# VectorE adds a recurrent layer's input in SBUF, ScalarE takes the lambda scaling, GpSimd a product of the head norm; new orders, no loop

**Profiler page.** The page is one execution under the profiler, slowest core; times in us unless marked ns, Lnnn a source line. Parts: engine busy times, 40 slices in busy tenths (PEclk is TensorE's granted clock), DMA queues, the critical chain, the costliest instruction groups (busy, mean ns, idle before and its releaser), DMA issues. The chain is left out here.

```text
span 4584.3 us, 66231 instructions
## 1 busy us (share of the span) xinstructions
PE 4351.3 (95%) x17934; PEld 2782.0 (61%) x17934; DVE 4161.6 (91%) x6815; ACT 3026.4 (66%) x5435; POOL 2948.1 (64%) x3332
## 2 busy tenths in 40 slices
PE   3678999999999999999999999999999999999998
PEld 1345566666666666666666666666666666666655
DVE  6989999999999999999999999999999999998442
ACT  1456776667677667767766777676677767766553
POOL 3667777676676666667666676766667776675110
PEclk6779999999999999999999999999999999999999
DMA  2000000000000000000000000000000000000000
GB/s 96 10 10 10 10 15 10 10 11 19 11 15 15 7 13 11 19 11 15 15 2 19 11 19 11 15 15 2 19 11 19 11 15 15 1 19 6 5 5 10
DMA packets 44375, 64.20 MB, mean 14 GB/s; under 512 B 1952, under 2 KB 34848, under 8 KB 43552
## 3 DMA queue, kind: packets, MB, share of 16 engines
q1 hardware_dynamic: 43072, 55.87, 3.8%
q10 hardware_dynamic: 864, 3.35, 0.2%
HBM read 42.44 MB, written 16.78 MB: 13 GB/s over the span
## 5 line engine op out<-in xcount | busy, mean ns | idle before, releaser
L1064 PE MATMUL pz<-hs,wgru 128*128 128x512 f32 x1536 | 725.8, 595 | 0.0
L1064 PE MATMUL ph<-hs,wgru 128*128 128x512 f32 x1536 | 724.0, 594 | 0.0
L460 POOL TENSOR_TENSOR prod_g<-ve,qk 128x512 f32<-128x512 f32 x512 | 657.4, 1305 | 63.3 <-DVE qk L763 62.5
L639 ACT ACTIVATE mn<-tu,m_rs 128x256 f32<-128x256 f32 x1024 | 495.7, 564 | 301.0 <-POOL m_rs L429 300.9
L899 DVE TENSOR_TENSOR_SCAN gh<-ga,gh 128x512 f32<-128x512 f32 x512 | 608.6, 1205 | 24.5 <-issue 23.9
L812 DVE TENSOR_REDUCE wv<-prod 128x128 f32<-128x2048 f32 x256 | 583.7, 2280 | 3.9
L646 ACT ACTIVATE hs<-tu,cols 128x512 f32<-128x512 f32 x512 | 372.6, 784 | 322.2 <-PE tu L1094 320.5
L425 POOL TENSOR_TENSOR m_rs<-m_mv,consts 128x4 f32<-128x4 f32 x256 | 249.1, 973 | 521.0 <-DVE m_mv L914 519.9
L804 DVE TENSOR_TENSOR prod<-qk,kv 128x2048 f32<-128x2048 f32 x256 | 582.1, 2274 | 0.4
L421 POOL TENSOR_TENSOR r<-r,neg_half 128x16 f32<-128x16 f32 (+1 forms) x256 | 512.4, 2001 | 20.1
L419 POOL TENSOR_TENSOR r<-r,consts 128x1 f32<-128x1 f32 x128 | 157.2, 1228 | 537.6 <-ACT sq L567 537.6
(11 more groups left out here) (124 smaller groups left out, 9076.8 us busy)
## 6 DMA issues: line engine op xcount, KB each, us to landing
xa<-in_x SPq DMA_DIRECT2D x32, 512.0 KB, 4.0
xT<-in_xt SPq DMA_DIRECT2D x32, 512.0 KB, 3.6
out_x<-xf SPq DMA_DIRECT2D x32, 512.0 KB, 2.9
wgru<-in_wgru SPq DMA_DIRECT2D x1, 4096.0 KB, 24.0
ff<-in_ff ACTq DMA_DIRECT2D x2, 1024.0 KB, 12.3
w12f<-in_w12f ACTq DMA_DIRECT2D x1, 768.0 KB, 9.3
wqkv<-in_wqkv SPq DMA_DIRECT2D x1, 768.0 KB, 13.2
wfuse<-in_wfuse SPq DMA_DIRECT2D x1, 512.0 KB, 24.7
```

The lines of the kernel that those rows point to most:

```text
L460: nc.gpsimd.tensor_tensor(first_d[:, d], v_dh[:, d].unsqueeze(2).broadcast_to([P, 2, HD, H]), k_eh.unsqueeze(1).broadcast_to([P, 2, HD, H] ...
L639: nc.scalar.activation(mn[:, j], tu[j // 2][:, (j % 2) * D:(j % 2 + 1) * D], ACT.Identity, scale=m_rs[:, 0, j:j + 1], bias=m_rs[:, 1, j:j ...
L1064: last = nc.tensor.matmul(zh[z][:, :], wgru[:, v, z, i, c * P:(c + 1) * P], src[:, i], start=i == 0, stop=i == C - 1)
```

**Timings so far.**

| what | value |
|---|---|
| median of 3 runs | 4582.78 us (4581.51 to 4584.33) |
| the profiled execution's own time | 4586.19 us |
| span of the profile | 4584.3 us |
| TensorE matmul (PE) busy | 4351.3 us, 95% |
| VectorE (DVE) busy | 4161.6 us, 91% |
| ScalarE (ACT) busy | 3026.4 us, 66% |
| GpSimd (POOL) busy | 2948.1 us, 64% |
| mean granted TensorE clock | 0.977 |

**Computes.**

```python
# attention, per token, 16 heads of 16
kv1 = einsum('bshe,bshd->bsed', K1, V) * SCALE
kv2 = einsum('bshe,bshd->bsed', K2, V) * SCALE
w1 = einsum('bshe,bsed->bshd', Q1, kv1)
w2 = einsum('bshe,bsed->bshd', Q2, kv2)
attn = w1 - lmb * w2
attn = (1.0 - LAMBDA_INIT) * _rms(attn, g2)      # x * rsqrt(mean(x*x) + EPS) * g2
...
# the recurrent stack, once forward and once backward
for i in range(4):
    h_new = _mingru(h, Wz[i], bz[i], Wh[i], bh[i])
    if i > 0:
        h_new = h_new + h
    h = _layernorm(h_new, gamma, beta)
```

**Patch.**

- In the last two recurrent layers (units `v >= 4`, four per sequence) VectorE adds `hs` to `gh` in SBUF after the scan (`m_res`), and the transpose takes one term instead of two. Layer 1 still adds in PSUM.
- The scaling of the second half of `kv` by minus lambda moves from VectorE to ScalarE (`a_kv`).
- The head norm's two products change places: GpSimd multiplies `wv` by g2 (`a_wg`), and then VectorE multiplies by the inverse root (`a_at`), one VectorE product instead of two.
- All entries of `TIMES` are new, so all engines have new orders, and all rounds are written out.

```diff
+APART_FROM = PER_SEQ - 2 * DIRS
...
-    for t in range(-2, 2):
-        period(t)
-    with eng.Fori(2, NPAIR - 2) as t:
-        run_pieces(order, pieces, t, LAGS, enter)
-    for t in range(NPAIR - 2, NPAIR + 2):
+    for t in range(-2, NPAIR + 2):
         period(t)
...
+            def a_wg(s, j):
+                pool.wait_ge(A["w"].sem, A["w"].at(s, 2 * j + 1))
+                pool.wait_ge(A["at2"].sem, A["at2"].at(s, j - 1))
+                nc.gpsimd.tensor_tensor(at[:, :].rearrange("p (h d) -> p h d", d=HD),
+                                        wv[:, :].rearrange("p (h d) -> p h d", d=HD),
+                                        g2_row.unsqueeze(1).broadcast_to([P, H, HD]), ALU.mult)\
+                    .then_inc(A["wg"].sem, 1)
...
+            def a_kv(s, j):
+                act.wait_ge(A["kvr"].sem, A["kvr"].at(s, 2 * j + 1))
+                nc.scalar.activation(kv_lo, kv_lo, ACT.Copy, scale=neg_lam[:, 0:1]).then_inc(A["kv"].sem, 1)
...
-            def a_kv(s, j):
-
-                dve.wait_ge(A["kvr"].sem, A["kvr"].at(s, 2 * j + 1))
-                second = kv_de[:, :, HALF:]
-                nc.vector.tensor_scalar(second, second, neg_lam[:, 0:1], None, ALU.mult).then_inc(A["kv"].sem, 1)
...
+                if n == 0:
+                    dve.wait_ge(A["wg"].sem, A["wg"].at(s, j - 1))
...
-            def a_at1(s, j):
-
+            def a_at(s, j):
+
+                dve.wait_ge(A["wg"].sem, A["wg"].at(s, j))
                 dve.wait_ge(A["r2"].sem, A["r2"].at(s, j))
-                dve.wait_ge(A["at2"].sem, A["at2"].at(s, j - 1))
-                nc.vector.tensor_tensor(heads, wv[:, :].rearrange("p (h d) -> p h d", d=HD),
-                                        r2[:, :].unsqueeze(2).broadcast_to([P, H, HD]), ALU.mult)\
-                    .then_inc(A["at1"].sem, 1)
-
-            def a_at(s, j):
-                dve.wait_ge(A["at1"].sem, A["at1"].at(s, j))
-                nc.vector.tensor_tensor(heads, heads, g2_row.unsqueeze(1).broadcast_to([P, H, HD]), ALU.mult)\
+                nc.vector.tensor_tensor(heads, heads, r2[:, :].unsqueeze(2).broadcast_to([P, H, HD]), ALU.mult)\
                     .then_inc(A["at"].sem, 1)
...
+            def m_res(s, arg):
+                q, v = arg
+                if v < APART_FROM:
+                    return
+                dve.wait_ge(U[q]["scan"].sem, U[q]["scan"].at(s, C * v + C - 1))
+                nc.vector.tensor_tensor(gh[:, v % 2], gh[:, v % 2], hs[:, DIRS * q + v % DIRS], ALU.add)\
+                    .then_inc(U[q]["res"].sem, 1)
...
-                pe.wait_ge(U[q]["scan"].sem, U[q]["scan"].at(s, C * v + C - 1))
-                terms = (gh[:, v % 2], hs[:, DIRS * q + v % DIRS])[:1 if v < DIRS else 2]
+                if v < APART_FROM:
+                    pe.wait_ge(U[q]["scan"].sem, U[q]["scan"].at(s, C * v + C - 1))
+                else:
+                    pe.wait_ge(U[q]["res"].sem, U[q]["res"].at(s, v - APART_FROM))
+                terms = (gh[:, v % 2], hs[:, DIRS * q + v % DIRS])[:2 if DIRS <= v < APART_FROM else 1]
```

More of the change, by code:

```diff
@@ L111 @@
     "pe": {
[L112 to L119, removed]
+        "A": {"qk": 3.4613, "v": 3.5348, "t2": 14.3958, "w1": 15.8805, "w2": 17.9608, "t3": 20.1269, "ffn": 21.5316,
+              "t4": 22.7849},
@@ new lines @@
+        "M": {"z": (0.0064, 1.6358), "h": (0.7272, 1.8405), "turn": (3.5558, 3.5914), "back": (4.7793, 4.8141)},
+        "S": {"fuse": ((32.2556, 32.2877, 32.2897, 32.4469), (52.2136, 52.2779, 52.4199, 52.5998)),
+              "f_t": ((36.0924, 37.1884), (53.9223, 54.2455)),
+              "f_g": ((38.0426, 38.4173, 40.6478, 41.0847, 42.4964, 42.7154, 44.4692, 45.4542), (56.115, 56.9296,
+             57.3676, 57.8649, 59.5086, 60.1846, 60.8247, 62.2021)),
+              "f_o": ((46.0623, 46.5878, 48.6713, 48.8563), (63.9162, 64.8068, 66.6967, 67.9029))},
@@ L120 @@
     },
     "act": {
[L122 to L129, removed]
[3 rows of a table added]
+              "norm": (3.9011, 3.9441, 3.9879, 4.0253), "back": (4.8851, 4.9614)},
@@ L130 @@
+        "S": {"f_n": ((33.1491, 33.3658, 33.3757, 33.7443), (53.1783, 53.3626, 53.4069, 53.5991)),
+              "f_t": ((36.9951, 37.5524), (54.3234, 55.5706)),
+              "f_g": ((38.0675, 38.3711, 41.4323, 41.505, 42.6915, 44.1949, 44.444, 45.5279), (56.5685, 57.2415,
+             58.4505, 59.3218, 59.9272, 61.5769, 61.8772, 62.2355))},
     },
     "dve": {
[3 rows of a table removed]
-        "M": {"nb": 1.4857, "clip": 1.685, "scan": (1.8651, 2.0551), "stat": (2.7052, 2.7345, 2.7698, 2.8209),
-              "mean": 3.0621},
@@ L137 @@
-        "S": {"ln1": (-37.412, -18.9369), "x4": ((31.8775, 32.2996), (52.1226, 52.433)), "f_ln": (32.4383, 52.5813),
-              "out": ((45.8932, 47.2564, 48.0928, 48.3149), (63.4034, 64.0769, 66.0098, 67.8655))},
+        "A": {"elu": 3.1536, "kvp": 4.0701, "kvr": (4.6066, 5.1102), "wp": (6.1206, 7.0464), "wr": (6.3236, 7.5809),
+              "rmsa": 9.1791, "at": 11.7341, "rmsc": 12.9948, "x2": 17.535, "bn2": 17.6713, "mv2": 18.8519,
+              "x3": 20.68, "bn3": 20.8866, "mv3": 20.9967},
@@ L139 @@
+        "M": {"nb": 1.3396, "clip": 1.6521, "scan": (1.7803, 2.024), "stat": (2.763, 2.7726, 2.8023, 2.8376),
+              "mean": 2.8927, "res": 2.0661},
+        "S": {"ln1": (-37.7922, -18.0051), "x4": ((32.0514, 32.1436), (52.2522, 52.5016)),
+              "f_ln": (32.3085, 52.5825),
+              "out": ((46.2722, 46.6465, 48.298, 48.6724), (64.4236, 65.4507, 66.4968, 67.7665))},
     },
     "pool": {
-        "A": {"kvg": (3.9978, 4.2767, 4.7013, 4.7173), "rmsa": 9.9053, "rmsb": 12.2233, "rmsc": 14.9543,
-              "mv2": 18.4336, "mv3": 21.5578},
@@ L143 @@
[L143 to L146, removed]
+        "A": {"kvg": (3.6138, 4.8205, 5.162, 5.2129), "rmsa": 9.6929, "rmsb": 12.6275, "rmsc": 14.9629,
+              "mv2": 20.4325, "mv3": 21.5116, "wg": 9.6279},
+        "M": {"mean": 3.4537},
+        "S": {"ln1": (-36.9212, -17.6374),
+              "keep": (2.8283, 5.0402, 8.1957, 10.9429, 21.9079, 23.6363, 29.3679, 30.1737),
+              "f_ln": (33.3506, 53.4467), "xb": (34.8367, 57.9129)},
@@ L150 @@
         "M": {},
-        "S": {"load": (-46.7465, -33.167), "store": (48.1809, 69.8505), "load_t": (-38.9051, -24.3072)},
+        "S": {"load": (-48.9976, -24.7173), "store": (44.0022, 64.8193), "load_t": (-36.7932, -23.1672)},
     },
@@ L317, in build @@
             ("relu", NJ, nc.scalar), ("v", NJ, nc.scalar), ("exp", NJ, nc.scalar), ("elu", NJ, nc.vector),
-            ("kvp", NJ, nc.vector), ("kvg", 4 * NJ, nc.gpsimd), ("kvr", 2 * NJ, nc.vector), ("kv", NJ, nc.vector), ("wp", 2 * NJ, nc.vector),
+            ("kvp", NJ, nc.vector), ("kvg", 4 * NJ, nc.gpsimd), ("kvr", 2 * NJ, nc.vector), ("kv", NJ, nc.scalar), ("wp", 2 * NJ, nc.vector),
             ("w", 2 * NJ, nc.vector), ("sq", NJ, nc.scalar), ("ms", NJ, nc.vector), ("r2a", NJ, nc.gpsimd),
-            ("r2", NJ, nc.gpsimd), ("at1", NJ, nc.vector), ("at", NJ, nc.vector), ("ms3", NJ, nc.scalar), ("r3a", NJ, nc.gpsimd), ("r3", NJ, nc.gpsimd), ("gf", NJ, nc.scalar),
+            ("r2", NJ, nc.gpsimd), ("wg", NJ, nc.gpsimd), ("at", NJ, nc.vector), ("ms3", NJ, nc.scalar), ("r3a", NJ, nc.gpsimd), ("r3", NJ, nc.gpsimd), ("gf", NJ, nc.scalar),
             ("at2", NJ, nc.vector), ("xa", NJ, nc.gpsimd), ("t2", NJ, nc.tensor), ("e2", NJ, nc.scalar),
@@ L335, in build @@
             ("u", C, nc.tensor), ("e", C, nc.scalar))} for q in range(PAIR)]
+        for q in range(PAIR):
+            U[q]["res"] = event(f"u{q}_res", PER_SEQ - APART_FROM, nc.vector)
         def after(event, s, q, v, n, k, i):
@@ L510, in f_xb @@
                                         ALU.add).then_inc(Fv["xb"].sem, 1)
-            run_all(pool, "pool", {"ln1": a_ln1, "kvg": a_kvg, "rmsa": a_rmsa, "rmsb": a_rmsb, "rmsc": a_rmsc, "mv2": a_x2,
+            run_all(pool, "pool", {"ln1": a_ln1, "kvg": a_kvg, "rmsa": a_rmsa, "wg": a_wg, "rmsb": a_rmsb, "rmsc": a_rmsc, "mv2": a_x2,
                                    "mv3": a_x3, "keep": m_keep, "mean": m_mean, "f_ln": f_ln, "xb": f_xb})
@@ L555, in a_em @@
                 nc.scalar.activation(em[:, :], em[:, :], ACT.Copy, bias=-1.0).then_inc(A["em"].sem, 1)
+            kv_lo = kv[:, :].rearrange("p (d e) -> p d e", d=HD)[:, :, HALF:]
+            def a_kv(s, j):
+                act.wait_ge(A["kvr"].sem, A["kvr"].at(s, 2 * j + 1))
+                nc.scalar.activation(kv_lo, kv_lo, ACT.Copy, scale=neg_lam[:, 0:1]).then_inc(A["kv"].sem, 1)
             def a_sqa(s, j):
@@ L668, in f_g @@
                     .then_inc(Fv["hid"].sem, 1)
-            run_all(act, "act", {"em": a_em, "relu": a_relu, "v": a_v, "exp": a_exp, "sqa": a_sqa,
+            run_all(act, "act", {"kv": a_kv, "em": a_em, "relu": a_relu, "v": a_v, "exp": a_exp, "sqa": a_sqa,
                                  "sqb": a_sqb, "g3": a_g3, "t2": a_t2, "w1": a_w1, "t3": a_t3,
@@ L945, in _ @@
```

(6 more changed lines are left out.)

**Estimate beforehand.** TensorE bounds the middle before, VectorE after: 3,852 + 70 = 3,922 us of work, 3,960 at 99% busy, 40 less. With 5 us from draining, 4,583 - 40 - 5 gives about 4,538; predicted 4,540 us, range 4,500 to 4,600.

**Outcome.** The kernel now needs 2.4% more time.

The changed kernel takes 4691.27 us (median of 4 runs, 4691.26 to 4691.36) against 4582.18 us before. The ratio is 1.0237, with a 95% interval from 1.0226 to 1.0249: 109 us slower, where 42 us faster had been forecast.

What follows compares the result with a forecast made beforehand.

Steps and rivals of the forecast that it cites:

- The middle is limited by TensorE: Middle of the run, about 4,000 us: TensorE paces at over 496 of 500 us, VectorE at 96.3%; afterwards VectorE limits.
- VectorE's net is +70 us: VectorE, whole run: loses the g2 product, 53.4 us, and scaling, 35.9 us; gains 128 adds, estimated at 159 us.
- The product that GpSimd takes over: Middle stretches: ScalarE and GpSimd have about 30% free, so the scaling and product they take over should cost nothing directly.
- VectorE can be kept 99% busy: Middle stretches: VectorE filled nearly as TensorE is today, so 3,922 us of work take 3,960 us, 40 us less.
- TensorE falls to 94%: Middle stretches: without second transposes in the last two layers, TensorE's load falls to about 94% of the old time.
- The 231 us: TensorE's predicted saving: 1,024 second transposes of the last two layers dropped, at 0.226 us each.
- The loop's jumps: VectorE's waiting for issue, 23.9 us, expected to go, making the 99% share plausible.
- The way to the other side: VectorE keeps its idle 3.7%, 70 us are simply added, near 4,650 us; slower by over 0.2% had chance 0.17.

**Why the prediction was wrong.**

The main cause of the measured loss is the 128 adds of 128x1024 that VectorE makes in SBUF, 1.228 us each. Put alone into the old kernel they take it to 4694.94 us, 111 us slower. Taken back alone from the changed kernel, with its orders and everything else kept, they take it to 4567.22 us, 124 us faster. VectorE's two savings, 89 us, were nearly cancelled by 85 us that its untouched instructions lost in collisions with GpSimd.

- *The middle is limited by TensorE, with VectorE close behind, and the adds make VectorE the limit.* Right. TensorE's busy time per pair of sequences went from 266.5 to 264.9 us, VectorE's from 258.3 to 268.7.
- *VectorE's net is +70 us: 159 us for the adds less 89 for the g2 product and the scaling.* The adds were right, at 157 us, but the term was mis-sized. VectorE's busy time rose by 156 us (4161.6 to 4317.8). Instructions that the change does not touch became 85 us dearer, as in the new order they begin during a GpSimd instruction and end only after it: the product of q and kv went from 2274 to 2450 ns in the mean, the clamp of `ga` from 698 to 828 ns, the g3 product from 415 to 469 ns. Leaving out GpSimd's addition of the bias b2 alone gave back 24 us, 23 of them in the one product that collided with it, so such a collision costs its full price once VectorE sets the pace.
- *The product that GpSimd takes over costs nothing directly.* Wrong. 102 of VectorE's 256 clamps begin during it and take 1.03 us instead of 0.68, some 36 us in all. The move still paid: with the g2 product alone back on VectorE the changed kernel took 4733.87 us, 43 us more.
- *VectorE can be kept 99% busy, as TensorE was.* Wrong, and this step failed outright. VectorE reached 97% (268.7 of 276.4 us per pair), as it did with the adds alone in the old order (267.7 of 276.5). In the six further runs it stood between 95% and 97%. The 2% are worth over 5 us per pair, some 70 us in all. By these sizes, added up afterwards, the forecast of 4,540 us plus 86 us for the collisions and 70 for the filling would have been about 4,696.
- *TensorE falls to 94%, so it would feed VectorE freely.* Wrong in size. The 231 us came from the busy time of a group whose instructions alternate with another group's, and such times overlap. By the starts, a transpose every 0.11 us, the saving is 112 us. Much of that was then lost again: TensorE now waits 2.94 and 4.45 us for VectorE in each round, its granted clock falls to 0.50 (1.2 GHz) for 10.2 us, and that takes back about 3.9 us per pair of the 7.0; another 1.5 us are not accounted for. So TensorE stood at 96%, not 94%, and VectorE still waited for it, for instance 1.27 us in one round for the product that fuses the two directions, which runs in part at the lower clock.
- *The loop's jumps, 24 us of VectorE's waiting, go.* They went, but they were under 2 us of the 10.1 us that VectorE idled per pair. 7.7 us stayed, and its waits between 600 and 4200 us are nearly all for TensorE, 66.9 us in 13 rounds.
- *The way to the other side: VectorE keeps its idle share and the 70 us are simply added, 4,650 us.* This was the mechanism that came true, nearly. Idle fell only from 3.8% to 2.8%, and the added work was 156 us. One of its reasons did not show: VectorE has no wait for GpSimd's head product between 600 and 4200 us.

The other parts of the change are worth having without the adds: 4567.22 us is 0.34% under the kernel before. Taking the g2 product back from GpSimd costs 43 us in the changed kernel.

What stays open is why VectorE stops at about 97%. In the changed kernel it waits for TensorE and TensorE waits for it, at different places of the round; no run here separates the part of the lowered clock from that of the fixed orders. With the adds alone in the old kernel the clock stood at 0.50 for 61 us between 600 and 4200 us, against 133 us in the changed kernel, and a round was as long, which speaks against the clock as the main part.

**What to carry to other kernels.**

Where two engines are both over 95% busy, as here, work that moves from one to the other can be paid for in full by the receiver, and the giver's gain counts only up to the old gap between them; here the gap was 8 us per pair, and VectorE's work grew by 10. The giver's saving is read from the distance between starts, not from a group's busy time, and the receiver's filling from what it reached before, not from what the other engine reached. After any new order, compare the mean times of untouched VectorE instructions with those of before: a rise points to collisions with GpSimd's, which the order of time can show.

**What the runs showed of the hardware.**

- A float32 product of 128x2048 on VectorE took 4.45 us instead of 2.26 when it began 0.71 us into a GpSimd addition, and a 128x4 product on GpSimd took 2.15 us, where its median before was 0.20, when it began during such a product. Each ended only after the other engine's instruction had, by 2.15 and 0.06 us.
- Collisions moved with the order rather than going away: with the g2 product taken from GpSimd, the clamp fell from 828 to 696 ns and the adds rose from 1228 to 1522 ns.
- In a round where TensorE is 96% busy, its granted clock fell to 0.50 about the end of a wait of 2.94 us, for 6.8 us, and about the end of one of 4.45 us, for 3.4 us. In the kernel before, with no wait over 1.8 us, it stood at 1.00 from 600 to 4200 us.
